# Products of zeros added to the edges' sums on TensorE, in the first of three phases of a fused transformer kernel

**Profiler page.** The page is one execution under the profiler, slowest core; times in us unless marked ns, Lnnn a source line. Parts: engine busy times, 40 slices in busy tenths (PEclk is TensorE's granted clock), DMA queues, the critical chain, the costliest instruction groups (busy, mean ns, idle before and its releaser), DMA issues.

```text
span 2513.9 us, 38918 instructions
## 1 busy us (share of the span) xinstructions
PE 2036.8 (81%) x13610; PEld 1594.7 (63%) x13610; DVE 1426.1 (57%) x4130; ACT 1236.0 (49%) x2670; POOL 648.7 (26%) x663
## 2 busy tenths in 40 slices
PE   2766773587878888998899889989998999788884
PEld 1555552476557556875787578757875886665764
DVE  5877536453556675566556565666566356356522
ACT  3766413444446455555555564555455446335431
POOL 3111003333131133124223322332233124013052
PEclk9777885699889899999899999999999999899997
DMA  7100000112211211312132213221322312312121
GB/s 237 43 1 1 1 1 0 31 45 64 56 47 44 65 52 57 85 55 55 52 91 57 65 39 89 62 65 32 92 67 60 88 52 68 89 29 61 41 62 47
DMA packets 228948, 141.29 MB, mean 56 GB/s; under 512 B 116489, under 2 KB 206732, under 8 KB 228754
## 3 DMA queue, kind: packets, MB, share of 16 engines
q1 hardware_dynamic: 174320, 85.60, 13.4%
q0 software_dynamic: 16960, 34.74, 4.6%
q10 hardware_dynamic: 37474, 18.46, 2.6%
HBM read 82.48 MB, written 57.16 MB: 56 GB/s over the span
## 4 chain that ended last, share of the span: by engine, by line
PE 53%; DVE 24%; ACT 12%; issue 6%; DMA 2%; POOL 2%; SPq 1%; ACTq 0%; POOLq 0%; DVEq 0%
PE PS L908 17%; PE PS L876 9%; DVE AR L1085 3%; PE PS L1207 3%; PE PS L1170 3%; PE PS L1188 3%; PE PS L1433 2%; PE PS L1193 2%; ACT AR L1141 2%; DVE small L332 2%; ACT AR L837 2%; ACT AR L362 2%; DVE AR L795 2%; DVE xnT L1269 1%; PE PS L911 1%
## 5 line engine op out<-in xcount | busy, mean ns | idle before, releaser
L908 PE MATMUL PS<-AR,W 128*128 128x256 f32 x2560 | 653.0, 404 | 20.9 <-DVE AR L795 15.0
L795 DVE TENSOR_TENSOR AR<-AR,PS 128x512 f32<-128x512 f32 (+1 forms) x384 | 228.6, 597 | 653.9 <-ACT AR L837 525.8
L908 PEld LDWEIGHTS PS<-AR,W 128*128 128x128 f32 x2560 | 499.8, 204 | 92.1 <-issue 17.0
L837 ACT ACTIVATE AR<-PS 128x512 f32<-128x512 f32 (+1 forms) x384 | 201.1, 525 | 556.5 <-PE PS L908 439.1
L1085 DVE TENSOR_REDUCE AR<-PS 128x2 f32<-128x512 f32 x512 | 337.2, 688 | 160.0 <-PE PS L1170 155.6
L1141 ACT ACTIVATE AR<-PS 128x512 f32<-128x512 f32 x512 | 303.6, 600 | 236.3 <-PE PS L1193 231.9
L876 PE MATMUL PS<-AR,WO 128*128 128x256 f32 (+1 forms) x1536 | 357.7, 383 | 0.0
L876 PEld LDWEIGHTS PS<-AR,WO 128*128 128x128 f32 (+1 forms) x1536 | 295.5, 193 | 42.8
L1170 PE MATMUL PS<-AR 128*128 128x256 bf16 x1024 | 204.8, 287 | 40.4 <-DVE AR L1085 25.9
L743 POOL DMA_INDIRECT AR<-YE,gidx1c x128 | 128.8, 1007 | 379.8 <-issue 231.4
L743 POOL DMA_INDIRECT AR<-YE,gidx x128 | 128.3, 1002 | 350.9 <-ACT AR L1141 310.8
(11 more groups left out here) (359 smaller groups left out, 2771.5 us busy)
## 6 DMA issues: line engine op xcount, KB each, us to landing
AR<-XE SPq DMA_DIRECT2D x128, 128.0 KB, 2.1
YE<-AR ACTq DMA_DIRECT2D x128, 128.0 KB
AR<-QD SPq DMA_DIRECT2D x384, 32.0 KB
QD<-AR SPq DMA_DIRECT2D x8, 768.0 KB, 5.2
AR<-KD SPq DMA_DIRECT2D x64, 96.0 KB
W<-in_L_ffn_w_kernel_dram SPq DMA_DIRECT2D x2, 2560.0 KB, 13.5
OD<-AR SPq DMA_DIRECT2D x128, 36.0 KB
X<-in_L_attn_dense_dram SPq DMA_DIRECT2D x8, 512.0 KB, 4.5
```

The costliest lines, as they stand in the source:

```text
L795: ins = dve.tensor_tensor(hf[:, cols], gl[i % 2][:, cols], H[:, 2 * (i % 2) + 1, cols], ALU.mult)
L837: ins = act.activation(gl[i % 2][:, cols], H[:, 2 * (i % 2), cols], ACT.Gelu_apprx_tanh)
L908: mm = pe.matmul(H[:, b0, b * CAP:(b + 1) * CAP], w0[:, e, hb * P:(hb + 1) * P], xeT[e % 2], start=True, stop=True)
```

**Old kernel.**

- median of 3 executions: 2505.13 us
- the profiled execution: 2515.66 us
- its span, first to last instruction: 2513.9 us
- TensorE busy: 2036.8 us (81%)
- VectorE busy: 1426.1 us (57%)
- ScalarE busy: 1236.0 us (49%)
- mean granted TensorE clock: 0.909

**Reference program.**

```python
x = x + 0.5 * int8_product(layernorm(x), rhs)             # rows and rhs rounded to int8
x = x + nystrom_with_edges(layernorm(x), rows, cols, vals) # first attention
x = x + 0.5 * int8_product(layernorm(x), rhs)
x = x + 0.5 * experts_top2(layernorm(x), router, w0, w1, wo)
x = x + attention_16_heads(layernorm(x), wq, bq, wu, bu)
x = x + attention_16_heads(layernorm(x), wq, bq, wu, bu)
x = x + 0.5 * experts_top2(layernorm(x), router, w0, w1, wo)
```

```python
contrib = adj_vals * data[adj_rows, adj_cols]
A_raw = segment_sum(contrib, adj_rows, num_segments=n)
```

**Change tried.**

`edges_pe` gets a table, `LULL`. Ahead of a column's two waits TensorE now issues products of the zero tile into the same sums: 4 ahead of columns 1 and 2, 10 ahead of column 8, 6 ahead of column 10 and 1 ahead of each of the twelve others. These are 36 a group and 288 in all, beside the 768 products of the edges. They add zero to the open accumulation. They wait for nothing and signal nothing; the semaphores stay as they were.

```diff
@@ -1423,9 +1423,13 @@
+        LULL = {1: 4, 2: 4, 8: 10, 10: 6}
+
         def edges_pe(pe, g, lo, hi):
             for j in range(lo, hi):
                 q = j % DEEP
+                for _ in range(LULL.get(j, 1)):
+                    pe.matmul(H[:, j % 2, 0:SEQ], zrow[:, 0:P], zrow, start=False, stop=False)
                 pe.wait_ge(S["ed_v"], 3 * EG * g + 3 * (j + 1))
                 pe.wait_ge(S["ed_a"], 2 * EG * g + 2 * (j + 1))
                 for u in range(2):
```

**Forecast.** In phase A no engine is full, VectorE is busiest and TensorE is partly at 1.2 GHz. Two thirds of 16.2 us is 10.8, less 1.74 is 9.1 us; 2505.13 - 9.1 = 2496 us, range 2486 to 2509 us.

**After the run.** Run time went down by 0.6%.

The changed kernel took 2494.49 us (median of 7, 2490.57 to 2496.68), the kernel before beside it 2505.79 us (median of 7, 2493.5 to 2514.63). The ratio is 0.994, with a 95% interval of 0.9921 to 0.996. The ratio is not the quotient of the medians, which lie 11.3 us (0.45%) apart. The prediction was 2496 us.

The account below looks back on a forecast made before the run.

Parts of the forecast that it names:

- The first stretch: Phase A, column 2 to product 1, where TensorE sets the time: a kept clock would give 14.2 us together.
- The zeros' own price: Each zero 0.109 us at the high level, 0.213 us low; hidden except ahead of columns 3 and 4, 1.74 us.
- two thirds of 16.2 us: Share of both stretches' gain taken as kept, since the clock stayed up in two of three groups: 10.8 us.
- the singles: One zero ahead of each of the twelve other columns; only those ahead of columns 3 and 4 priced, 1.74 us.
- The second stretch: Phase A, columns 10 to 15 with column 0 behind: 1.95 us from groups 0, 1 and 7, nothing in 3 to 6.
- the new pause ahead of column 0: Phase A: a faster TensorE would run out of columns sooner and wait ahead of column 0; no size given.
- signs of being wrong: First-stretch clock below 0.8, no pause ahead of column 0 in groups 3 to 5 with 0.213 us zeros, gain outside phase A.
- The clock is kept in every group: Rival, phase A: the clock stays up in all groups, 14.5 us gained, 2490.6 us; chance 0.25.
- Falls as often: Rival, phase A: the clock falls as often, only elsewhere; 1.7 to 3.4 us more, 2507 to 2508.5 us; chance 0.19.
- Zeros at the low level: Rival, column 10 through column 1: zeros run at low clock ahead of ready columns; 14.4 us more, 2519.5 us; chance 0.09.
- The offset: Whole execution: the profiled one lies 10.5 us above the median of the three shown, kept as constant.

Follow-up runs that it names:

- the two runs with 67 zeros: Kernel before plus 67 zeros a group, mostly ahead of columns 0, 2, 8 and 10, none ahead of 3 to 7 and 9: 2492.64 us against 2508.35 us, ratio 0.9935.

**Why the prediction was right, and where only by luck.**

**The place.** Right and shown. The first stretch gains 13.0 us, more than phase A's 10.8 us, and it does so with the clock there; at one clock, 1.00, it takes the same with zeros ahead of columns 1 and 2 as without (4.20 and 4.19 us in group 1). Summed over the eight groups in one way, it takes 60.0 to 64.3 us in the three profiles of before and 62.6 to 71.4 us in the four runs without zeros ahead of columns 1 and 2, but 45.8 to 49.8 us in the six profiles with them (62.1 us with 16 more a group, of which some 14 us are those 16). None of the four gains time; with columns 1 and 2 alone the times gain 4.9 of some 12 us. What the zeros ahead of columns 8 and 10 add in time, which gain none by themselves, stays open: no run took apart the two with several profiles each.

**The zeros' own price.** 0.109 us at full clock, right to the hundredth. Hidden ahead of columns 8 and 10, right: the chain holds none of them. Ahead of columns 1 and 2 they were hidden in seven groups of eight; in group 4, at the low level, they cost 0.2 us (in the second profile of the change the chain holds them in groups 1 and 6). Ahead of columns 3 and 4 the term was mis-sized. I gave it 1.74 us in eight groups. Groups 2 to 5 pay, 5.98 against 5.77 us, and in group 7, in front of the bands, the chain holds the two as well; groups 0, 1 and 6, without an early step, take 4.20 against 4.19 us, since product 1 waits for VectorE's first scaling anyway. So it is some 1.1 us. Ahead of columns 11 to 15 I put the price at nothing "if the clock is high", and it was not in five groups: the 4.2 us on the chain there have no place in the sum.

**What is kept.** I took two thirds of 16.2 us from three groups of one execution. The sum came out near (9.1 us forecast, 10.8 us in the first pair of profiles, 284.77 - 274.83 = 9.9 us between the means of three profiles before and two after). But its two terms were off in opposite ways. The first stretch gained 13.0 us where two thirds of it less the singles was 7.8 us. The first stretch kept the clock nearly as the rival of the kept clock had it: seven of eight groups at 0.99 or 1.00. The second stretch was to gain 1.3 us and lost about 1 us over the eight groups: groups 0 and 1 gained the 0.35 us each that I had worked out, but group 7 lost 0.3 us instead of gaining 1.25 us, and group 6, which had the full clock before, lost 1.4 us. So the nearness of 9.1 us is in part luck. The evidence for the two thirds was itself chance: in another execution of the same kernel groups 1 and 2 lose the clock too. Two of three groups were no frequency, only one draw.

**The clock's pieces.** Right: about 3 us left ahead of column 8 (2.98), about 1.2 us ahead of column 2 (1.25 in three groups, less in the others), a clock over 0.85 in phase A (0.90), and falls that go on near column 8. Wrong: under 1 us ahead of column 10; it is 1.0 to 2.4 us in seven groups of eight. Half right: the new pause ahead of column 0. It comes behind groups 1 to 3; behind groups 4 and 5 there is none and two zeros each ran at 0.21 us, and group 5's first stretch is at 0.78, both of which I had named as signs of being wrong. Where VectorE and ScalarE set the time, full clock gave nothing, as forecast: the second stretch of groups 2 to 5 takes 7.06 to 7.08 us before and after, at 0.67 to 1.00.

**The rivals.** "The clock is kept in every group" is not what the change does, but the two runs with 67 zeros come near it: the copies are 14.7 and 12.8 us earlier than in the first profile of before, where this rival had 14.5 us. The Trainium skill, page "TensorE: Matmul & The Clock Gate", section "Loop structure matters more than you think", says that matmuls that follow each other without long waits keep the clock; the traces of those runs agree, at 0.98, but for the bands of group 7, where it fell without a wait. "Falls as often" is what the runs with zeros only elsewhere show. "Zeros at the low level" happened in part: in group 4 the eight delayed column 2 by 0.2 us, as that rival reckoned (0.21), and in the second stretch of five groups two singles each ran at the low level. The singles alone are slower by about as much as that rival had, 10.6 and 14 us, but not as it said: the loss lies in the first stretch (71.4 us) and not in columns 10 to 15 (57.6 us).

**The offset.** I kept the profiled execution's 10.5 us over the median as constant. It was the long rest of that execution (2230.4 us, where the two other profiles of before have 2216.6 and 2217.4 us), so taking it out was right, and reading the 20.5 us between the two spans as gain would have been wrong.

**What to carry to other kernels.**

Before work is added to hold a clock, find the stretch in which that engine sets the time, and put the work into the idle time just ahead of it: 36 products a group, eight of them placed so, gave 0.6%, and 36 elsewhere nothing. Full clock in a stretch that another engine paces is worth nothing, and work added without regard to place can cost: the 96 singles alone made the kernel slower by 0.4%, for a reason that stays open. And where the state of the clock differs between executions, take several profiles of both kernels before a share is read from a few groups of one.

**What was not expected of the hardware.**

The same program loses the clock at different places in each execution: groups 1 and 2 at 1.00 in two profiles of the kernel before and at 0.50 and 0.61 in the third, whose phase A ends 5 to 7 us later. The clock can fall in the middle of uninterrupted work: in the second run with 67 zeros TensorE was busy for 5.96 of the 5.96 us ahead of the fall in group 7, for the most part with the small products of the bands. Behind phase A, identical instructions took 2213.9 to 2230.4 us.
